# Merging two blocks of attention-output products per head pair into one block, half a pair later

### Which function is being tuned?

```python
def layer(x, W_K, W_Q, W_V, W_O, gate_w, w1, b1, w2, b2):
    n = layernorm(x)                                   # 8 x 512 x 256
    k, q, v = (einsum('ihd,bpd->biph', W, n) for W in (W_K, W_Q, W_V))   # 16 heads of 64
    s = einsum('biph,biqh->biqp', k, q)
    a = softmax(where(causal, s, -1e10) / 8)
    z = einsum('biph,biqp->biqh', v, a)                # the z products
    x = x + einsum('df,bqf->bqd', W_O, z_flat)
    n = layernorm(x).reshape(-1, 256)
    g, i = top_k(softmax(n @ gate_w), 2)
    y = einsum('enh,ehd->end', gelu(n @ w1 + b1), w2) + b2
    return x + einsum('end,ne,n->nd', y, selected(i), g.sum(-1))
```

### What was edited?

All four key blocks of the z products of pair p-1 now stand in slot (p, 1), where blocks 1 to 3 stood; the block at the end of slot (p, 0) is gone. The amount of arithmetic is the same. The waits of the first block move along with it.

```diff
-            def head_outputs(b, p, keys):
-                wait(pe, pt_copied, b, 3 * NH, 6 * p + 4 if keys[0] == 0 else 6 * p + 6)
-                if keys[0] == 0:
-                    wait(pe, z_lo, b, NPAIR, p)
...
-                for j in keys:
+            def head_outputs(b, p):
+                wait(pe, pt_copied, b, 3 * NH, 6 * p + 6)
+                wait(pe, z_lo, b, NPAIR, p)
...
+                for j in range(NT):
                     for head in range(2):
...
-                if keys[-1] == NT - 1:
-                    last.then_inc(z_ready, 1)
+                last.then_inc(z_ready, 1)
...
                         if ab == 1 and not (first and p == 0):
-                            head_outputs(b, p - 1, (1, 2, 3))
+                            head_outputs(b, p - 1)
...
                         if not (first and h == 0):
                             transposes(b, h - 1, (2,))
-                        if ab == 0 and not (first and p == 0):
-                            head_outputs(b, p - 1, (0,))
...
             transposes(NB, -1, (0, 1, 2))
-            head_outputs(NB, -1, (0,))
             pe.wait_ge(sc_masked, 4 * NH * NB)
             selT_unit(0, 0)
-            head_outputs(NB, -1, (1, 2, 3))
+            head_outputs(NB, -1)
```

More of the change, by code:

```diff
@@ L996, in transposes @@
                     last.then_inc(pt_ready, 1)
-            def head_outputs(b, p, keys):
-                wait(pe, pt_copied, b, 3 * NH, 6 * p + 4 if keys[0] == 0 else 6 * p + 6)
-                if keys[0] == 0:
-                    wait(pe, z_lo, b, NPAIR, p)
[L1005 to L1008, removed]
-                for j in keys:
+            def head_outputs(b, p):
+                wait(pe, pt_copied, b, 3 * NH, 6 * p + 6)
+                wait(pe, z_lo, b, NPAIR, p)
+                if p == 0:
+                    wait(pe, aux_free, b, AUX, 6 if isinstance(b, int) and b == 0 else 4)
+                if p == HALF:
+                    wait_aux(b, K_V1[3] + 1)
+                for j in range(NT):
                     for head in range(2):
```

### Where does the old version spend its time?

The page is one execution under the profiler, slowest core; times in us unless marked ns, Lnnn a source line. Parts: engine busy times, 40 slices in busy tenths (PEclk is TensorE's granted clock), DMA queues, the critical chain, the costliest instruction groups (busy, mean ns, idle before and its releaser), DMA issues.

```text
span 1163.7 us, 22806 instructions
## 1 busy us (share of the span) xinstructions
PE 1102.1 (95%) x6744; PEld 870.1 (75%) x6744; DVE 863.4 (74%) x2627; ACT 817.4 (70%) x2040; POOL 88.6 (8%) x68
## 2 busy tenths in 40 slices
PE   4999999999998999999899999999998799999997
PEld 3677777777776777777677777787776688888887
DVE  4987878787877787888688887877787455555554
ACT  4887878777876778787778787878788345454543
POOL 3200000000000000000000000000004111111110
PEclk9999999999998999999999999999999799999999
DMA  5511111121111111111111111112122000000001
GB/s 199 157 44 37 38 37 38 37 56 38 37 38 39 38 37 38 37 43 40 33 41 51 38 37 37 38 37 56 37 63 68 1 19 20 14 9 14 18 18 37
DMA packets 24362, 49.74 MB, mean 43 GB/s; under 512 B 2961, under 2 KB 15281, under 8 KB 24241
## 3 DMA queue, kind: packets, MB, share of 16 engines
q1 hardware_dynamic: 24240, 48.29, 15.3%
HBM read 10.53 MB, written 4.19 MB: 13 GB/s over the span
## 4 chain that ended last, share of the span: by engine, by line
PE 78%; ACT 10%; DVE 6%; issue 5%; DMA 0%; ACTq 0%; DVEq 0%; POOL 0%
PE kq_bank L932 17%; PE aux_bank L932 15%; PE z_bank L1013 12%; PE pt_bank L994 10%; PE sc_bank L980 10%; PE sc_bank L1068 6%; PE pt_bank L932 3%; ACT s_sb L483 3%; ACT pt_sb L495 2%; ACT k_dup L469 2%; PE aux_bank L958 1%; DVE pt_sb L896 1%; PE sc_bank L1065 1%; PE sc_bank L932 1%; DVE s_sb L715 1%
## 5 line engine op out<-in xcount | busy, mean ns | idle before, releaser
L483 ACT ACTIVATE s_sb<-s_sb,neg_max 128x512 f32<-128x512 f32 (+3 forms) x512 | 282.7, 557 | 15.7 <-DVE neg_max L715 13.6
L715 DVE CUSTOM_DVE_ANT_0 s_sb<-sc_bank,mask 128x512 f32<-128x512 f32 (+3 forms) x512 | 220.6, 487 | 83.9 <-PE sc_bank L980 81.5
L932 PE MATMUL kq_bank<-xnT,w_split 128*128 128x512 f32 x960 | 261.5, 408 | 9.9 <-DVE k_dup L694 4.3
L932 PEld LDWEIGHTS kq_bank<-xnT,w_split 128*128 128x128 f32 x960 | 170.2, 190 | 75.7 <-issue 32.6
L495 ACT ACTIVATE pt_sb<-pt_bank 128x512 f32<-128x512 f32 (+1 forms) x384 | 199.0, 518 | 26.8 <-PE pt_bank L994 26.1
L994 PE MATMUL pt_bank<-ident,s_sb 128*128 128x128 f32 x1280 | 190.0, 280 | 20.2 <-ACT pt_sb L495 15.1
L980 PEld LDWEIGHTS sc_bank<-k_dup,q_stk 128*128 128x128 f32 x1024 | 171.7, 189 | 28.5 <-issue 7.2
L728 DVE TENSOR_SCALAR s_sb<-s_sb,row_inv 128x512 f32<-128x512 f32 (+3 forms) x512 | 178.0, 390 | 9.5 <-DVE row_inv L724 0.6
L980 PE MATMUL sc_bank<-k_dup,q_stk 128*128 128x512 f32 (+3 forms) x1024 | 177.5, 316 | 6.4 <-issue 6.4
L994 PEld LDWEIGHTS pt_bank<-ident,s_sb 128*128 128x128 f32 x1280 | 141.6, 142 | 42.8 <-issue 15.0
L1013 PE MATMUL z_bank<-pt_sb,v_sb 128*64 128x512 f32 (+3 forms) x1024 | 168.9, 451 | 1.7 <-DVE zT L733 1.7
(11 more groups left out here) (110 smaller groups left out, 955.9 us busy)
## 6 DMA issues: line engine op xcount, KB each, us to landing
k_dup<-k_dup SPq DMA_DIRECT2D x128, 256.0 KB, 3.6
x_sb<-x SPq DMA_DIRECT2D x8, 512.0 KB, 7.6
y<-x_sb SPq DMA_DIRECT2D x8, 512.0 KB, 2.9
v_sb<-w SPq DMA_DIRECT2D x8, 256.0 KB, 3.8
pt_sb<-wk_t SPq DMA_DIRECT2D x1, 1024.0 KB, 6.0
pt_sb<-wq_t SPq DMA_DIRECT2D x1, 1024.0 KB, 8.1
s_sb<-wv_t SPq DMA_DIRECT2D x1, 1024.0 KB, 10.1
pt_sb<-wo_t SPq DMA_DIRECT2D x2, 512.0 KB, 4.0
```

Of the source, the lines that this page charges most:

```text
L483: act.activation(s, s, ACT.Exp, bias=neg_max[:, h % 2, t:t + 1], scale=-1.0, accum_out=row_sum[:, h % 2, t:t + 1]).then_inc(exp_done, 1)
L715: dve.tensor_tensor_reduce(out=s_sb[:, h % 2, S_AT[t]:S_AT[t] + n], in0=sc_bank[unit][:, at:at + n], in1=mask[:, SEQ - n:SEQ], scale=-SCAL ...
L932: last = pe.matmul(out_ap, s, v, start=(n == 0), stop=(n == len(terms) - 1))
```

### How fast was the old version?

| quantity | before |
|---|---|
| median of three runs | 1164.7 us (1161.77 to 1165.0) |
| span of the profiled execution | 1163.7 us |
| TensorE matmul busy | 1102.1 us (95%) |
| VectorE busy | 863.4 us (74%) |
| ScalarE busy | 817.4 us (70%) |
| z products, L1013, busy | 168.9 us, 1024 instructions |
| TensorE idle for ScalarE's pt_sb copies, L994 | 15.1 us in 36 waits |
| start of third transposes to start of z block, 441.43 to 441.74 us | 0.31 us |
| start of third transposes to start of projection, 419.77 to 419.91 us | 0.14 us |

### What happened to the run time?

Change in run time: +0.24%.

The merged kernel takes 1166.45 us (median of 20 runs, 1162.96 to 1168.51) against 1164.0 us (1161.51 to 1165.0) for the kernel before in the same comparison: ratio 1.0024, 95% interval 1.0015 to 1.0032. It is slower by about 2.5 to 3 us. The spans of the two profiled executions are 1165.7 and 1163.7 us.

The account below looks back on a forecast made before the run. TensorE, busy 95% of the span, was taken to bound the attention phase. Terms of +15, -4 and -5 us were put at about +5 us, less a little for earlier evictions: 1168.5 us, range 1156 to 1177.

Parts of the forecast that it names:

- +15: About 17 slots like (4,0), where TensorE would just wait without the z block: nothing saved, 0.88 us added in the next slot.
- -4: Some 30 slots with a V projection: a net 0.05 to 0.2 us saved in each, -4 us.
- -5 us: Some 15 slots with output products have room for the whole saving: -5 us.
- The saving per pair: Merged, a pair loses 1.18 us in its first-head slot and gains 0.88 us in its second: 0.30 us saved without waits.
- Slots with a V projection: In (6,0) the eviction ends at 441.77, so only 0.93 of 1.18 us can be had; net 0.05 to 0.2 us each.
- Slot (4,0): The eviction ends at 413.08, the Q projection starts at 413.13: nothing saved there, 0.88 us added in the next slot.
- Slot (0,0) and the last batch: Slot (0,0) looks like (4,0); in the last batch (6,0) and (7,0) have no V projection and count with them.
- a little for evictions that move up: Unsized deduction from the sum of about +5 us, for VectorE's evictions coming earlier.
- 17 plain slots: Slots (4,0), (0,0) and, in the last batch, (6,0) and (7,0): about 17 with nothing saved, +15 us together.

### Why was the prediction right, and which terms were not?

**Main cause.** Slots (p, 0) and (p, 1) are those of the first and second head of pair p. The merged block saves TensorE time, 0.33 us where nothing waits, but the split block had been filling waits for VectorE to take the K projection out of its bank (the K eviction): ahead of the Q projection in the first-head slots that hold no V or output products, and at the two back edges of the loop over batches, where a new pass begins. Merging gives those back as idle time. In an ordinary batch the two cancel (108.68 to 108.60 us), and the two back edges then decide the sign. With the two blocks put back at the back edges alone the kernel took 1162.45 us instead of 1166.45 us, level with or just under the kernel before (1164.27 us there); with them put back in the two plain slots of every batch, (0,0) and (4,0), and merged elsewhere, it took 1153.89 us, about 1% faster than the kernel before.

**Direction and total.** Slower was called likeliest, at 1168.5 us from 1164.7; measured was 1166.45 us from 1164.0, +0.24%, small but clear of the noise. The mechanism, time saved per pair against waits for the K eviction, was right. The sum was right in sign in part by luck: its terms of +15, -4 and -5 us (together +6, put at about +5) in fact cancel (the first came to some 9 us, the other two to some 5 us each, as worked out below), and the loss came largely from a term that was not in it.

**The saving per pair: right.** The forecast was 0.30 us where nothing waits. Pairs whose slots hold output products went from 16.55 to 16.22 us, 0.33 us saved, some 5 us over 15 slots.

**Slots with a V projection: right on the whole.** A net saving of 0.05 to 0.2 us a pair was forecast, because the projection would run into the eviction. Pairs 2 and 6 gained 0.04 us, pair 3 0.21 us, pair 7 0.40 us, on average 0.17 us, so some 5 us over about 30 slots; pair 7's second slot has nothing but z between its two sets of transposes and grew by 0.67 us only.

**Slot (4,0): right.** It was to keep its length, as the projection there already followed the eviction, while (4,1) grew by 0.88 us; it went from 6.02 to 5.98 us, and (4,1) from 6.73 to 7.61 us. With two blocks put back in this pair of slots alone the kernel took 1159.82 us, 6.6 us less for eight occurrences.

**Slot (0,0) and the last batch: over-sized.** They were taken to be like (4,0), 0.88 us each. In ordinary batches (0,0) fell from 5.64 to 5.39 us and (0,1) rose from 6.93 to 7.63 us, a loss of 0.45 us. In (0,0) VectorE reached the eviction earlier: it ended 4.10 us after the slot's scores began before and 3.84 us after, an effect that the prediction named but took for small ("a little for evictions that move up"). In (0,1) the next K projection, which before came at 696.06 us behind the Q eviction's end at 696.00 us, no longer waited some 0.16 us for it. In the last batch pair 6 lost nothing, pair 4 did not grow (13.69 to 13.64 us), and the batch up to the first expert product was 0.66 us shorter. So the 15 us for 17 plain slots were nearer 7 x 0.84 + 7 x 0.45 = 9.0 us, and the whole sum away from the edges was near zero, not +5 us.

**The back edges: missed.** The prediction took slot (0,0) to be the same in each batch. After the loop's branch VectorE's masked maxima come late, and at the second edge the K eviction ends at 580.5 us with or without z products ahead of it (14.36 and 14.22 us after slot (7,1) began). TensorE's wait for it went from 1.54 to 3.29 us, after which the granted clock was 0.50 and the projection took 2.93 instead of 1.67 us. The Trainium skill, "TensorE: Matmul & The Clock Gate", section "HAM oscillation — how this bites in real kernels", describes a matmul stream that falls back to half rate through its waits for DMA data; the wait here is for VectorE, and this trace agrees on the rate, with 0.50 granted in 580.5 to 583.3 us. The size of the edge term varies: at the first back edge the kernel before had a slow stretch as well (0.52 in 352.0 to 358.5 us after 3.34 us without work). The profiles show 2.1 us between the kernels at the two edges; the runs with the edges undone, 4.0 us faster, leave an estimated 2.6 us once the 0.45 us of an ordinary slot (0,0) are taken off for each of the three pairs changed.

**What stays open.** Why VectorE's first masked maximum comes some 2 us late after the branch was not separated. The Trainium skill, "Runtime: NRT & Kernel Launch", section "Instruction fetch mechanics", says that a taken branch whose target is not at hand stalls for a fetch of instructions. TensorE and ScalarE idling there 1.49 and 2.48 us with no releaser in the profile fits that; no run here tested it. VectorE's own last 1.93 us there the profile puts down to TensorE's transposes (L994), but by the code this maximum waits only for transposes of the slot before.

### What carries over to other kernels?

Before work is joined into one block, look at what each piece stood ahead of: a piece that is dear on the busiest engine may be free where that engine would wait for another, and only the places with room ahead of the next wait should get the joined form. Price the change slot by slot, and price the loop's edges by themselves, since they are not like the slots inside. A wait that grows can cost more than its length, as what follows it may run at the lower clock: here the projection behind the longer wait took 2.93 us instead of 1.67.

### What did the runs show that was not expected?

At a back edge the idle stretch cost twice only where the slow work behind it had no wait left to fall into. With the two blocks put back at the back edges, the slow clock at the second one fell on transposes and z products ahead of a wait that remained (0.59 us), at no loss; with the merged block it fell on the projection and the scores of the next slot, at 1.3 and 1.1 us. This is no rule: with two blocks in both plain slots, one edge of the profile still had its projection at 2.93 us after a wait of 2.47 us. And the back edge is far dearer than one slot: the three slots around it took 22.67 and 23.79 us before, against 18.07 us inside a pass.
